# Reordering the lead of an eight-core graph-attention block

## What was changed

The order of the lead is changed, on five engines. Two maxima of the adjacency and two exponentials of it are computed ahead of the projections' results, one maximum of them while VectorE waits for `mine_turned`; the overall maximum is taken at `u` = 1 instead of 3. The maximum of head 0 is joined at `u` = 4 instead of 7. On the DMA queue the stores of the last block of rows (`store_qk(2)`, `store_v(2)`) go behind `place_neg_max` of heads 0 and 1, and the staging buffer of that block moves from the ring's tile 0 to its tile 3, so that ScalarE waits for the stores ahead of tile 3 of head 1, not in the lead. GpSimd instead of VectorE multiplies the 96 queries' probabilities; it clears `o_t` early, and holds its first `split_adj` until `blocks_ready`. TensorE's idle matmuls go on through `u` = 14, half as wide and into another bank.

```diff
 EXPS_AFTER = ((6,), (2, 5, 6))
-MAXIMA_AFTER = ((4,), (1, 3, 4))
+MAXIMA_AFTER = ((4, 4), (1, 3, 4))
 EARLY_MAXIMA = 3
-EXTRA_TURN = 3
+EXTRA_TURN = 4
+LATE_TILE = 3
 V_TURN = 9
...
-    return len(EXTRA_TILES) + (h - 1) * TILES if h else 0
+    return (h - 1) * TILES
...
         stage = []
-        for words in (in_ring(stage_words), ring[:, 0:stage_words]):
+        for words in (in_ring(stage_words), ring[:, LATE_TILE * N:LATE_TILE * N + stage_words]):
             halves = words.bitcast(F16)
...
         shifted_ready, exp_done = sem("shifted_ready"), sem("exp_done")
-        vec_probs, side_probs, pool_probs = sem("vec_probs"), sem("side_probs"), sem("pool_probs")
+        vec_probs, side_probs, pool_probs, extra_probs = sem("vec_probs"), sem("side_probs"), sem("pool_probs"), sem("extra_probs")
         tile_summed, sums_copied = sem("tile_summed"), sem("sums_copied")
...
                 load_v(h)
-            for i in (1, 2):
-                store_qk(i)
-                store_v(i)
-
+            store_qk(1)
+            store_v(1)
             for h in range(2):
...
                 place_neg_max(h)
+            store_qk(2)
+            store_v(2)
...
                 nc.gpsimd.memset(part, 0.0).then_inc(pads_set, 1)
+            nc.gpsimd.memset(o_t[:], 0.0).then_inc(o_pads_set, 1)
             pool.wait_ge(xt_ready, len(ROW_BANKS))
...
                 ts(adj_shift[A, t:t + 1], adj_max[A, t:t + 1], -2.0, None, ALU.mult).then_inc(adj_shift_ready, 1)
+                if t == EARLY_MAXIMA:
+                    pool.wait_ge(blocks_ready, 1)
                 if t >= EARLY_MAXIMA:
...
                 split_adj(t)
-            nc.gpsimd.memset(o_t[:], 0.0).then_inc(o_pads_set, 1)
             pool.wait_ge(adj_split, TILES)
...
                 weigh_v(h)
+            for c, (t0, t1) in enumerate(EXTRA_TILES):
+                pool.wait_ge(exp_done, c + 1)
+                part = probs_extra[A, t0:t1, :]
+                tt(part, part, adj[A, t0:t1, N - EXTRA:N], ALU.mult).then_inc(extra_probs, 1)
             for h in range(1, HEADS + 1):
...
+
+            exps = [0]
+
+            def next_exp():
+                if exps[0] < TILES:
+                    exp_adj(exps[0])
+                    exps[0] += 1
...
             load_table(ACT.Exp)
+            next_exp()
...
             act.wait_ge(ones_set, 2)
-            exps = [0]
-
-            def next_exp():
-                if exps[0] < TILES:
-                    exp_adj(exps[0])
-                    exps[0] += 1
-
+            next_exp()
             for k in range(2):
...
                 if u == TILES + 1:
-
-                    for i in range(len(STORES)):
-                        for w in range(3):
-                            act.wait_ge(qk_stored[i][w], 16)
                     act.wait_ge(neg_top_ready, 1)
...
                         copy_sums(h - 1)
+                    if (h, i) == (1, LATE_TILE):
+                        for stored in qk_stored:
+                            for w in range(3):
+                                act.wait_ge(stored[w], 16)
                     act.wait_ge(shifted_ready, parts_before(h) + 2 * i + 1)
...
                 ts(mine_h[M, s, :], mine_x[M, s, :], own_mv[M, s, 0:1], own("r")[:, s:s + 1], ALU.subtract, ALU.mult).then_inc(mine_ready, 1)
+            next_maximum()
             dve.wait_ge(mine_turned, 1)
...
                     low_part(k, c)
-                    if c in MAXIMA_AFTER[k]:
+                    for _ in range(MAXIMA_AFTER[k].count(c)):
                         next_maximum()
...
-                if u == 3:
+                if u == 1:
                     dve.wait_ge(adj_max_ready, TILES)
                     nc.vector.reduce_max(top_max[A], adj_max[A], AX_X).then_inc(top_max_ready, 1)
-                elif u == 5:
+                elif u == 3:
                     dve.wait_ge(top_turned, 1)
                     nc.vector.tensor_reduce(top_one[:], adj_ps[0:1, 0:ROWS], AX_X, ALU.max, negate=True).then_inc(top_found, 1)
-                elif u == 7:
+                elif u == EXTRA_TURN:
+                    join_parts(0)
+                elif u == 5:
                     dve.wait_ge(top_spread, 1)
                     ts(neg_top[:], adj_ps[:, P:P + 1], 2.0, None, ALU.mult).then_inc(neg_top_ready, 1)
-                    join_parts(0)
             join_parts(1)
...
+            first_lead(2 + TILES, len(FIRST_MAXIMA))
             dve.wait_ge(e_ready, TILES)
-            for c, (t0, t1) in enumerate(EXTRA_TILES):
-                dve.wait_ge(exp_done, c + 1)
-                part = probs_extra[A, t0:t1, :]
-                tt(part, part, adj[A, t0:t1, N - EXTRA:N], ALU.mult).then_inc(vec_probs, 1)
-            first_lead(2 + TILES, len(FIRST_MAXIMA))
...
-            def warm(n):
+            def warm(n, bank=adj_ps, w=BANK):
                 for i in range(n):
-                    mm(adj_ps, ident[:], o_rows[0][:].rearrange("p c j -> p (c j)")[:, 0:BANK], start=True, stop=True)
+                    mm(bank[:, 0:w], ident[:], o_rows[0][:].rearrange("p c j -> p (c j)")[:, 0:w], start=True, stop=True)
...
                     pe.wait_ge(v_weighted, 1)
-                pe.wait_ge(vec_probs, c + 1)
+                pe.wait_ge(extra_probs, c + 1)
                 for t in range(*EXTRA_TILES[c]):
...
                 even_scores(h, s)
-                if u < 4:
-                    warm(WARM[6])
+                if u:
+                    warm(WARM[6], o_ps, BANK // 2)
                 if u == TILES + 1:
...
-                if u == 4:
+                if u == 2:
                     pe.wait_ge(top_max_ready, 1)
                     nc.tensor.transpose(adj_ps[0:1, 0:ROWS], top_max[0:ROWS, :], ident[0:ROWS, 0:ROWS]).then_inc(top_turned, 1)
-                elif u == 6:
+                elif u == 4:
                     pe.wait_ge(ones_set, 3)
...
                     mm(adj_ps[:, P:P + 1], ones_row[:], top_one[:], start=True, stop=True).then_inc(top_spread, 1)
```

## What the kernel has to compute

```
h = relu(layernorm(x)); x = x + hyperbolic_gnn(h, adj)     # x: 1354 x 128, adj: 1354 x 1354
h = relu(layernorm(x))
q, k, v = ((h @ W.T).reshape(128, 1354, 8) for W in (Wq, Wk, Wv))   # 128 heads of width 8
a = einsum('dnh,dmh->dnm', q, k) * 128 ** -0.5 + adj + adj
out = einsum('dnm,dmh->dnh', softmax(a, axis=2), v)
x = x + out.reshape(1354, 1024) @ Wo.T
```

## The kernel as it stood

| what | before |
|---|---|
| median of 3 runs | 437.21 us (436.82 to 438.52) |
| the profiled execution's own time | 436.72 us |
| its span on the slowest core | 434.8 us |
| TensorE (PE) busy | 412.8 us (95%) |
| VectorE (DVE) busy | 373.3 us (86%) |
| ScalarE (ACT) busy | 376.9 us (87%) |
| GpSimd (POOL) busy | 335.2 us (77%) |
| chain that ended last, PE's share | 81% |
| one GpSimd product of a tile (line 564), mean | 1.629 us |
| first GpSimd product of a tile of head 1 begins | 85.61 us |
| last step of `split_adj` on GpSimd (line 536) begins | 80.59 us |

### Its profile

How to read it: one execution, slowest core, us unless ns; L and a number is a source line. 1 busy time by engine, 2 the same in 40 slices (tenths; PEclk the granted TensorE clock), 3 DMA queues, 4 the chain that set the end, 5 groups by cost and what they waited for, 6 DMA issues and landing times.

```text
span 434.8 us, 9491 instructions; the slowest of 8 cores (432.1 to 434.8 us)
## 1 busy us (share of the span) xinstructions
PE 412.8 (95%) x3165; PEld 150.1 (35%) x3165; DVE 373.3 (86%) x1102; ACT 376.9 (87%) x627; POOL 335.2 (77%) x281
## 2 busy tenths in 40 slices
PE   6979987699999999999999999999999999999995
PEld 3655822233332333333233323333333233333343
DVE  4897798779999999999999999999989899997873
ACT  2746897579999999999999999999999999997751
POOL 5031588769888988898889888888989898887760
PEclk9999996579999999999999999999999999999998
DMA  6997338100101101010101010101010101001100
GB/s 175 285 338 280 72 89 178 47 6 11 38 20 25 29 18 36 13 35 11 38 12 37 9 38 12 35 11 42 7 44 2 45 10 38 1 10 40 34 2 8
DMA packets 25159, 23.75 MB, mean 55 GB/s; under 512 B 18681, under 2 KB 21795, under 8 KB 24600
## 3 DMA queue, kind: packets, MB, share of 16 engines
q1 hardware_dynamic: 25112, 23.16, 19.8%
HBM read 19.55 MB, written 3.51 MB: 53 GB/s over the span
## 4 chain that ended last, share of the span: by engine, by line
PE 81%; DVE 7%; SPq 5%; DMA 3%; ACT 2%; issue 1%; DVEq 0%; ACTq 0%
PE o_ps L1250 27%; PE t_ps L1227 14%; PE s_ps L1195 13%; PE t_ps L1234 12%; PE s_ps L1203 5%; PE s_ps L1227 2%; PE s_ps L1111 2%; SPq L424 2%; SPq L385 1%; DMA x_rows<-in_x 1%; PE s_ps L1144 1%; DVE o_rows L1021 1%; PE s_ps L1212 1%; PE t_ps L1296 1%; ACT ring L747 1%
## 5 line engine op out<-in xcount | busy, mean ns | idle before, releaser
L564 POOL TENSOR_TENSOR ring<-ring,adj_sb 124x682 f32<-124x682 f32 (+1 forms) x176 | 286.6, 1629 | 50.0 <-ACT ring L747 47.8
L747 ACT ACTIVATE ring<-t_ps 124x842 f32<-124x842 f32 x176 | 154.2, 876 | 16.8 <-PE t_ps L1234 12.1
L1250 PE MATMUL o_ps<-ring,v_sb 124*9 124x339 f32 (+4 forms) x1408 | 133.3, 450 | 0.9 <-DVE ring L1009 0.8
L988 DVE CUSTOM_DVE_ANT_0 diff<-s_ps,diff 128x512 f32<-128x512 f32 x171 | 117.2, 686 | 2.4 <-issue 2.4
L1227 PE MATMUL t_ps<-q_ops,k_ops 64*128 64x512 f16 (+1 forms) x440 | 109.9, 390 | 0.4 <-ACT ring L747 0.2
L687 ACT ACTIVATE diff<-s_ps 128x512 f32<-128x512 f32 x171 | 102.5, 599 | 4.2 <-PE s_ps L1195 3.2
L978 DVE TENSOR_REDUCE part_max<-s_ps 128x1 f32<-128x330 f32 x171 | 84.7, 495 | 0.9 <-PE s_ps L1203 0.8
L1212 PE MATMUL s_ps<-k_ops,q_ops 63*128 63x512 f16 x171 | 76.9, 450 | 0.9 <-DVE part_max L988 0.5
L1195 PE MATMUL s_ps<-pair_ops,q_ops 63*128 63x512 f16 x171 | 74.8, 437 | 1.0 <-ACT diff L687 1.0
L1009 DVE TENSOR_TENSOR ring<-s_ps,adj_sb 124x512 f32<-124x512 f32 x88 | 60.8, 691 | 13.4 <-ACT s_ps L752 12.4
L1009 DVE TENSOR_TENSOR ring<-t_ps,adj_sb 124x512 f32<-124x512 f32 x88 | 60.7, 689 | 12.7 <-ACT t_ps L752 11.6
(11 more groups left out here) (210 smaller groups left out, 350.2 us busy)
## 6 DMA issues: line engine op xcount, KB each, us to landing
adj_sb<-in_adj_t SPq DMA_DIRECT2D x2, 2708.0 KB, 23.9
k_ops<-k_split SPq DMA_DIRECT2D x68, 42.3 KB, 1.9
q_ops<-q_split SPq DMA_DIRECT2D x32, 84.6 KB, 2.4
adj_sb<-in_adj_t SPq DMA_DIRECT2D x1, 2031.0 KB, 33.6
ring<-in_wqk SPq DMA_DIRECT2D x1, 1024.0 KB, 11.4
ring<-in_adj_mine SPq DMA_DIRECT2D x1, 1001.0 KB, 11.2
v_sb<-v_rows SPq DMA_DIRECT2D x17, 47.6 KB
o_cols<-o_sb SPq DMA_DIRECT2D x45, 11.9 KB
```

Of the source, the lines that this page charges most:

```text
L564: tt(probs[t][A, cols], probs[t][A, cols], adj[A, t, cols], ALU.mult).then_inc(pool_probs, 1)
L747: nc.scalar.activation(probs[i][A, 0:EDGES[2]], pair_ps[A, 0:EDGES[2]], ACT.Exp, scale=SCALE).then_inc(exp_done, 1)
L988: nc.vector.tensor_tensor_reduce(out=d, in0=max_ps(m)[0][1], in1=d, scale=1.0, scalar=LOWEST, op0=ALU.add, op1=ALU.max, accum_out=part_max ...
L1250: ins = mm(o_ps[32 * c:32 * c + VROW, at:at + w], v_sb[b][0:ROWS, t * VROW:(t + 1) * VROW], probs[t][0:ROWS, c0:c0 + w], start=t == 0, sto ...
```

## Expected

TensorE was to bound from head 1's fifth tile, at 1.9 us a tile; in the lead, ScalarE's exponentials, VectorE and the landing of head 1's maxima. Terms -4 - 2.5 + 1.1 = -5.4 us gave 432.0 us, range 429.5 to 435.5.

## Measured

The edit cost 1.1% of the run time.

The changed kernel takes 442.28 us (median of 6 runs, 441.65 to 443.07), the kernel before in the same sessions 437.87 us (6 runs). The ratio is 1.011, with a 95% interval of 1.0084 to 1.0136: slower by 1.1%. The profiled execution took 442.09 us, its slowest core spans 440.2 us. In some executions the cores of one die show a lower granted clock and the time is longer; the ratios, and the medians given with the experiments, leave these out.

A forecast was written before the change was run, and what follows sets the result against it.

The forecast's parts named there:

- keeps TensorE busy: In the lead, where TensorE was only 67% busy at granted clock 0.50, the change was to keep it at work.
- With a higher clock the first four tiles lose some 2.5 of their 3.3 us of excess: Head 1's first four tiles, 10.9 us against 7.6 at the steady pace, were to get some 2.5 us shorter.
- What was to be left as a bound in the lead: ScalarE's five exponentials beside the first maxima, then VectorE, and the landing of head 1's maxima; no separate size given.
- the landing of head 1's maxima: The arrival of head 1's maxima, named last among the bounds left in the lead; no size given.
- Head 1's first scores 4 us earlier: End of the lead: DMA wait gone, head 0 joined earlier and VectorE freed were to bring these scores about 4 us forward.
- 1.1 us lost to the projections' delay: Before the projections: an exponential of 1.47 us on ScalarE ahead of the block copies was to delay them about 1.1 us.
- The sum: Whole kernel: -4 - 2.5 + 1.1 = -5.4 us, giving 432.0 us.
- The way to the other side: Strongest path to a slower kernel, about 440 us: low clock, late stores and the projections' delay; slower had chance 0.08.
- The clock part: Within the path to about 440 us: TensorE's clock stays low; no separate size given.
- the store part: Within the path to about 440 us: late stores hold tile 3 and the loads of head 3 by some 3 us.

## Looking back

### Why the prediction was wrong

The main cause: the idle matmuls meant to keep TensorE at work became the bound of the lead. With TensorE's clock at half, one takes 1.15 us in the chain of waits, between the score matmuls of two maxima, and a maximum takes 1.99 us instead of the 1.03 us that VectorE set in the kernel before (its reductions of two maxima in a row began at 73.69 and 74.72 us). At full clock, on the core where it came back first, a maximum took 1.13 us. With these matmuls taken out of the changed kernel it took 433.77 us instead of 442.28; with them put alone into the kernel before, that took 443.78 us instead of 437.53. So they cost 8.5 us in the one and 6.3 us in the other, and the rest of the change gains 437.53 - 433.77 = 3.8 us.

- *The change "keeps TensorE busy", and "With a higher clock the first four tiles lose some 2.5 of their 3.3 us of excess".* This is the step that failed: that idle matmuls cost nothing and bring the clock back. TensorE was kept busy, and the clock stayed at 0.50: on the slowest core from 58.6 to about 96 us, 100% busy in the records from 75 to 95 us. On three cores it came back at 94 to 97 us, later than on any core of the kernel before (86 to 92). The first four tiles took 11.4 us instead of 10.9 on the slowest core. On the five cores whose clock was back before them they took 8.4 us, which is 2.5 less than 10.9: the size of that term was right, its condition did not hold on the slowest cores. I counted idle matmuls as free since TensorE had been 67% busy, and did not lay their length at half clock beside VectorE's 1.03 us. The Trainium skill, "TensorE: Matmul & The Clock Gate", section "Part 1: The HAM clock gate", says that "the default state is throttled, and activity releases the throttle". By that rule the busy stretch should have had the full clock; the trace disagrees on three cores for about 30 us, and the trace decides.

- *What was to be left as a bound in the lead: five exponentials on ScalarE, then VectorE, then the landing of head 1's maxima.* Wrong as the change stood, since TensorE was the bound. Without the idle matmuls it is borne out in part: up to 63.3 us VectorE and its adjacency maxima stand in the chain that ended last, ScalarE had no idle time until 69.4 us and VectorE waited for it twice, 0.5 and 0.4 us, and then a maximum took 1.04 us with VectorE never idle. The landing of head 1's maxima is not in that chain. VectorE was freed of two adjacency maxima beside the first maxima, not three: three stood there before, one after.

- *Head 1's first scores 4 us earlier, and 1.1 us lost to the projections' delay.* Both terms were about right, but hidden by the idle matmuls. Without the idle matmuls the first scores came at 80.16 us on the slowest core instead of 82.92, though its projections began 43.37 - 41.74 = 1.6 us later: 2.8 us net, against 2.9 forecast. In the medians of the eight cores it is 2.0 us (79.3 instead of 81.3 us), with the projections 1.1 us later. The stretch between the two shrank from 40.6 to 36.7 us on the slowest core, 4.0 us, and from 40.1 to 36.8 us in the median, 3.3 us. In the changed kernel the projections' first matmul came 1.2 us later in the median of the cores, behind an exponential on ScalarE; two executions with the order of the kernel before differ by 0.5 us in this.

- *The sum: -4 us for the lead's waits, -2.5 for the clock in the first four tiles, +1.1 for the projections' delay.* Without the idle matmuls the first four tiles took 90.20 - 80.16 = 10.0 us on the slowest core, 0.8 less than before, with the clock at 0.50 until about 86 us. With 0.8 in place of 2.5 the sum is 3.7 us, and 3.8 us was measured. That they agree so closely is luck, since over the eight cores these tiles took 10.0 to 11.4 us without the idle matmuls and 9.7 to 10.9 us before. The rest of the miss is the idle matmuls' 8.5 us, a cost that had no term.

- *The way to the other side: the clock stays low, late stores hold tile 3, about 440 us.* The clock part came true, the store part did not: ScalarE's exponential of tile 3 waited for TensorE's scores, with the idle matmuls and without them. The loads of head 3 did start later (91.83 us instead of 79.25), but from the fifth tile on the changed kernel ran as before. Nor did GpSimd hold anything with the 96 queries' products: 2.51 us there, after which it waited 4.2 us for ScalarE in the changed kernel.

### What to carry to other kernels

A matmul issued only to keep TensorE busy is free only while its length, at the clock that TensorE then has, fits into the gap it fills. Where another engine sets a period of 1.03 us and the real matmuls already need about 0.85 us at half clock, there is no gap for 1.15 us more. Price such filler at the low clock, and look at every core: with the idle matmuls, the cores whose clock came back last were among the slowest in each of the profiles.

### What the runs showed of the hardware that was not expected

The granted clock did not follow TensorE's busy share in these records. In the kernel before, with TensorE 67% busy from 75 to 85 us on the slowest core, it came back at 86 to 92 us on all eight cores. In the changed kernel it stayed at 0.50 for about 30 us of unbroken matmuls on cores 1, 4 and 7, and came back after about 14 us on core 2, in the same execution. Without the idle matmuls, with TensorE 74% and 84% busy on the slowest core in the windows from 62 to 75 and 75 to 85 us, it came back at 85 to 88 us on all eight cores, a spread of about 3 us instead of some 20. With one more idle matmul than the changed kernel, two cores got it back at about 74 and 75 us and lost it again at about 84 and 85. Why the cores differ, and what would bring the clock back sooner, stays open: none of these runs held it at 1.00 through the lead.
